# One product of a seven-product scheme in an earlier unit, and new places in the order for its kept sum, for the low-rank products and for the weights' sums

## The diff under test

The put-off unit `p` of the third pair (pair 2) had the products 4, 5 and 6, and its `o` unit the products 0 to 3; now `o` has 0, 1, 2, 3 and 5, and `p` has 4 and 6. Product 5 goes on adding into the bank in which the sum after product 3 lies, so that sum is first copied to `kept` (`u2_out`). Product 4's start value (`u2`) is copied from there into its bank, and both this copy and the choice of the bank are put 2.9 and 1.9 quarters ahead of the `p` unit. The left factors are made in the order of the steps; for the fourth pair their sums have other times. The low-rank product that follows the last product comes one quarter later. The weights' sums (`t1` to `t4`) come two quarters later after their loads and their stores 1.8 quarters, and the second pair starts one quarter later.

```diff
-          x1=2.2, low=4.0, out=0.6,
+          x1=2.2, low=4.0, low_end=5.0, out=0.6, c22=0.2,
...
 LEFT_AT = (dict(s3=-9, s2=-3, s1=2.6, s4=6.6, op=(-8, -6, -2, 4.4, 8.4, 12.4, 16.4)),
-           dict(s3=-9, s2=-1, s1=2.6, s4=6.6, op=(-7.6, -3.6, 0.4, 4.4, 8.4, 12.4, 16.4)))
+           dict(s3=-9, s2=3.4, s1=4.6, s4=7.6, op=(-7.6, -3.6, -0.4, 4.4, 8.4, 12.4, 16.4)))
...
     if kind == "p":
-        return range(4, len(OPS))
-    return range(4 if pair == 2 else len(OPS))
+        return 4, 6
+    return (0, 1, 2, 3, 5) if pair == 2 else range(len(OPS))
...
-        for at, pair in ((0, 0), (28, 1)):
+        for at, pair in ((0, 0), (29, 1)):
             self.right_factors(pair, at, 14)
...
+            elif unit[0] == "p":
+
+                for tp in range(2):
+                    self.at(QUARTERS * self.first_step[unit], tp - 2.9, lambda unit=unit, tp=tp: self.kept_sum(unit[1], unit[2], tp))
...
             for i, stage in enumerate(("t1", "t2", "t3", "t4")):
-                self.at(start + apart * c, 6 + 0.8 * i, lambda c=c, stage=stage: self.add(stage, pair, c))
-            self.at(start + apart * c, 9.7, lambda c=c: stores(c))
+                self.at(start + apart * c, 8 + 0.8 * i, lambda c=c, stage=stage: self.add(stage, pair, c))
+            self.at(start + apart * c, 11.5, lambda c=c: stores(c))
...
+        elif pair == 3:
+            self.kept_before[blk, pair] = "u2", (self.op[blk, 2, 4], 1)
...
-        for m in range(len(OPS)):
-            self.at(start, when["op"][m], lambda m=m: self.add("op_hi", self.op[blk, pair, m]))
-            self.at(start, when["op"][m] + 0.8, lambda m=m: rest(m))
+        order = sorted(range(len(OPS)), key=lambda m: self.op[blk, pair, m])
+        for at, m in zip(when["op"], order):
+            self.at(start, at, lambda m=m: self.add("op_hi", self.op[blk, pair, m]))
+            self.at(start, at + 0.8, lambda m=m: rest(m))
...
-        if m == 4 and op[3] < k - 1:
-
-            self.add("u2", k, 0)
-            self.later(1.9, lambda: self.add("u2", k, 1))
+        apart = op[4] > op[5]
...
             elif m == 4:
-                self.main("mm", (k, 2 * tp), ("c12", (op[6], tp)))
+                if not apart:
+                    self.main("mm", (k, 2 * tp), ("c12", (op[6], tp)))
...
-            elif m == 3 and op[4] == k + 1:
-                self.later(AT["out"], lambda tp=tp: self.add("u2", op[4], tp))
+            elif m == 3:
+                self.later(AT["out"], lambda tp=tp: self.add("u2_out", k, tp) if apart else self.add("u2", op[4], tp))
             elif m == 4:
-                self.later(AT["out"], lambda tp=tp: self.add("c22", k, tp))
+                self.later(AT["c22"] if apart else AT["out"], lambda tp=tp: self.add("c22", k, tp))
...
-            self.later(AT["low"], lambda: self.low_rank(blk, (hi if m == 5 else lo)[0] // 2))
+            self.later(AT["low"] if m == 5 else AT["low_end"], lambda: self.low_rank(blk, (hi if m == 5 else lo)[0] // 2))
...
+    def kept_sum(self, blk, pair, tp):
+        k = self.op[blk, pair, 4]
+        self.main("mm", (k, 2 * tp), ("c12", (self.op[blk, pair, 6], tp)))
+        self.add("u2", k, tp)
...
                         elif m == 5:
+                            if o_step(blk, pair, 4) > k:
+                                w.wait_ge("u2_out", o_step(blk, pair, 3), tp)
                             bank = bank_of("v1_in", o_step(blk, pair, 3), tp)
...
+                elif stage == "u2_out":
+                    k, tp = key
+                    w.wait_ge("mm", k, 2 * tp + 1)
+                    w.wait_ge("v1_in", k, tp)
+                    copy(kept[:, 0, tp, :], bank_of("v1_in", k, tp)[:, :], "u2_out")
                 elif stage == "u2":
...
-                    w.wait_ge("mm", before, 2 * tp + 1)
                     emptied, of = order.main_before["mm", (k, 2 * tp)]
                     w.wait_ge(emptied, *of)
-                    copy(bank_of("mm", k, 2 * tp)[:, :], bank_of("v1_in", before, tp)[:, :], "u2")
+                    if o_step(blk, pair, 5) < k:
+                        w.wait_ge("u2_out", before, tp)
+                        copy(bank_of("mm", k, 2 * tp)[:, :], kept[:, 0, tp, :], "u2")
+                    else:
+                        w.wait_ge("mm", before, 2 * tp + 1)
+                        copy(bank_of("mm", k, 2 * tp)[:, :], bank_of("v1_in", before, tp)[:, :], "u2")
```

## What the kernel has to compute

```python
x = x + attn(cond(x, cond_weights, itok_B_0_15), Wq, Wk, Wv, Wo, ...)   # 32 heads, 8 KV heads, width 128
x = x + ffn(cond2(x, weight, bias, lora_a, lora_b, scaling, itok_B_1_7), W_base, ...)
# the end of attn:
out = jnp.einsum('bkgqs,bksd->bkgqd', attn, v)
out = out.reshape(b, H, s, HD).transpose(0, 2, 1, 3).reshape(b, s, H * HD)
return out @ Wo.T
```

## Baseline

| | |
|---|---|
| time, median of 3 runs | 2450.15 us (2449.34 to 2452.37) |
| profiled execution: its own time / span | 2451.36 us / 2449.5 us |
| TensorE matmul (PE), busy | 2389.1 us, 98% |
| VectorE (DVE), busy | 1717.5 us, 70% |
| ScalarE (ACT), busy | 1322.7 us, 54% |
| GpSimd (POOL), busy | 244.6 us, 10% |
| mean granted clock of TensorE | 0.992 |
| chain that ended last, by engine | PE 92%, DVE 4%, issue 1%, DMA 1%, ACT 1% |

### One profiled run, no edit

The page is one execution under the profiler, slowest core; times in us unless marked ns, Lnnn a source line. Parts: engine busy times, 40 slices in busy tenths (PEclk is TensorE's granted clock), DMA queues, the critical chain, the costliest instruction groups (busy, mean ns, idle before and its releaser), DMA issues.

```text
span 2449.5 us, 32848 instructions
## 1 busy us (share of the span) xinstructions
PE 2389.1 (98%) x11676; PEld 1981.6 (81%) x11676; DVE 1717.5 (70%) x2766; ACT 1322.7 (54%) x3265; POOL 244.6 (10%) x272
## 2 busy tenths in 40 slices
PE   7989999999999999999999999999999999999998
PEld 5877788888788888888788888888788888888787
DVE  5547968786845777777854777777774686868682
ACT  3235646465624656566633666665643575756560
POOL 0101000001021101010011101010010101000101
PEclk8989999999999999999999999999999999999999
DMA  5356453632632242424344242423254242424250
GB/s 207 121 192 238 160 201 138 222 122 86 204 116 96 78 146 75 150 71 137 112 159 145 69 155 69 155 70 103 87 191 138 69 138 87 135 89 131 68 198 35
DMA packets 88437, 316.13 MB, mean 129 GB/s; under 512 B 12716, under 2 KB 13228, under 8 KB 87124
## 3 DMA queue, kind: packets, MB, share of 16 engines
q1 hardware_dynamic: 70292, 247.14, 29.8%
q10 hardware_dynamic: 10944, 37.54, 4.1%
q0 software_dynamic: 7040, 29.36, 3.3%
HBM read 282.54 MB, written 31.46 MB: 128 GB/s over the span
## 4 chain that ended last, share of the span: by engine, by line
PE 92%; DVE 4%; issue 1%; DMA 1%; ACT 1%; ACTq 0%; POOL 0%; DVEq 0%; POOLq 0%
PE main L950 78%; PE pv_bank L1134 3%; PE qt_bank L1099 3%; PE s_bank L1115 2%; PE s_bank L1116 2%; PE pt_bank L1123 1%; PE pt_bank L950 1%; DVE ring L1399 1%; PE s_bank L950 1%; PE qt_bank L950 1%; DMA sums<-in_wo 1%; DVE acc L1402 0%; DMA t_scratch<-sums 0%; ACT prob L1295 0%; PE qt_bank L1038 0%
## 5 line engine op out<-in xcount | busy, mean ns | idle before, releaser
L950 PE MATMUL main<-ring,act_hi 128*128 128x512 f32 x3584 | 1151.5, 402 | 0.0
L950 PEld LDWEIGHTS main<-ring,act_hi 128*128 128x128 f32 x3584 | 643.1, 189 | 111.4
L950 PE MATMUL main<-ring,act_lo 128*128 128x512 f32 x1792 | 703.3, 392 | 0.0
L950 PE MATMUL main<-ring,lefts 128*128 128x512 f32 x2688 | 626.2, 391 | 12.3 <-ACT main L1145 12.3
L1399 DVE TENSOR_TENSOR ring<-raw,ring 128x1024 fp32r<-128x1024 f32 x448 | 548.7, 1228 | 71.1 <-ACT ring L1145 69.1
L950 PEld LDWEIGHTS main<-ring,lefts 128*128 128x128 f32 x2688 | 501.1, 188 | 117.5 <-ACT main L1145 14.9
L1145 ACT ACTIVATE ring<-raw 128x1024 fp32r<-128x1024 f32 x448 | 472.2, 1056 | 218.4 <-PE main L950 213.6
L950 PEld LDWEIGHTS main<-ring,act_lo 128*128 128x128 f32 x1792 | 337.6, 188 | 74.6
L1720 POOL TENSOR_TENSOR rstd<-mean,half 128x4 f32<-128x4 f32 (+1 forms) x192 | 174.5, 909 | 1619.3 <-DVE mean L1509 1619.3
L1295 ACT ACTIVATE prob<-score,peak 128x64 f32<-128x64 f32 x512 | 136.6, 337 | 172.1 <-DVE peak L1564 172.1
L1267 ACT ACTIVATE sq<-main 128x128 f32<-128x128 f32 x640 | 168.1, 276 | 62.6 <-PE main L950 60.2
(11 more groups left out here) (141 smaller groups left out, 2347.9 us busy)
## 6 DMA issues: line engine op xcount, KB each, us to landing
raw<-in_wq SPq DMA_DIRECT2D x128, 512.0 KB, 4.1
raw<-t_scratch SPq DMA_DIRECT2D x128, 512.0 KB, 3.3
raw<-in_wo SPq DMA_DIRECT2D x96, 512.0 KB, 3.3
raw<-in_wkv SPq DMA_DIRECT2D x64, 512.0 KB, 3.7
sums<-in_wo ACTq DMA_DIRECT2D x32, 512.0 KB, 6.8
t_scratch<-sums ACTq DMA_DIRECT2D x32, 512.0 KB, 3.7
raw<-f_scratch SPq DMA_DIRECT2D x32, 512.0 KB, 4.8
acc<-in_x POOLq DMA_DIRECT2D x16, 512.0 KB, 3.6
```

The source lines that it names most:

```text
L950: mm = eng.matmul(bank, a, b, start=start and n == 0 and m == 0, stop=stop and n == len(terms) - 1 and m == 2, skip_group_check=further)
```

## Forecast, written ahead of the run

TensorE was taken to bound the kernel, busy 98% of the span. From 2450 us, 10 us for the kept sum's waits and 5 us for block 0 were taken off, giving 2435 us, range 2427 to 2444.

## Measured

About level: a run takes 0.38% less time than it did.

The changed kernel takes 2441.29 us (median of 6 runs, 2440.80 to 2441.86). The kernel before, run beside it, takes 2450.65 us (6 runs, 2447.98 to 2452.37). The ratio is 0.9962, with a 95% interval of 0.9952 to 0.9972: 9.4 us faster. The profiled execution has a span of 2440.1 us.

What follows compares the result with a forecast made beforehand.

Steps and rivals of the forecast that it cites:

- TensorE's remaining waits: Whole kernel: TensorE is busy 98% of the span, so a gain can only come from its remaining waits.
- The kept sum: Short unit, two waits per block, 12.3 us in all: nearly all goes, counted as 10 us; VectorE may return 0.5 per block.
- Block 0: Start of block 0: later weight sums remove waits, TensorE some 9 us earlier, but only about 5 us is kept.
- 6.3 us for the key's low half: Start of block 0: VectorE's first weight sum stands ahead of the key; two quarters later, 5 to 6 us come back.
- 2.7 us for scaled queries: Block 0, second pair: the wait has the same cause as the key's, and mostly goes too.
- the second pair's late stores: Block 0: stores start 2.8 quarters later, ScalarE blocks about 5 us, TensorE gets back only about 5 of 9 us.
- The price of the other side: Late stores block ScalarE 10 us, new 3 us waits per block in third pair and short unit: 2456 us; slower 0.04.

## Looking back

### Why the range held, and where the sum was off

**What happened.** The change made the kernel 9.4 us faster (ratio 0.9962, 0.9952 to 0.9972). About two thirds, 1.55 us in each of four blocks, come from the short put-off unit, where two waits for the copies of the kept sum went. The rest, about 3.3 us by the traces, comes from the places of the weights' sums in block 0. The forecast was 2435 us, 2427 to 2444, and 2441.29 us lies in it. But both of its gains were put too high, 10 us for the 6.2 and 5 us for the 3.3, and the range held them because it was 17 us wide.

**TensorE's remaining waits decide: right.** It is busy 98% of the span before and after, and where the two traces move apart in block 0 or at a short unit, it is at a wait or in a stretch at the lower clock next to one.

**The kept sum was put at 10 us of its 12.3: too much; it gave 6.2.** The mechanism was right, since no such wait is left. But the prediction let VectorE give back 0.5 us per block, and it gave back about 1.5: TensorE arrived earlier and waited up to 1.75 us for the last step's scaled queries. The rows before could have warned of it. The second copy waited for VectorE's scaling, and the products behind it come to the same queue. The two parts of the change that act here are also not additive. With the first copy alone put ahead of the exponents' split in the kernel before, a block became 1.8 us shorter, although the second wait of 1.6 us stayed. With the moved product but the copies at their old places, it became 1.2 us shorter, although the first wait stayed. Both together gave 1.55. The moved product, its eight copies to SBUF and the long lead were thus not needed for this gain: the one moved copy had 2443.97 us, 6.0 us below the kernel before.

**What limits the short unit now.** It is VectorE's queue, where its work follows without a gap. Putting the fourth pair's `s3` behind the scaling left the time as it was (2441.45 us) and moved the wait to the probabilities. Doing only an eighth of that sum, at the place that it has in the changed kernel, also did nothing (2440.79 us), because VectorE then waited 0.84 us for ScalarE. Both together gave 3.9 us (2437.36 us).

**Block 0 was put at 5 us; it gave 3.3 by the traces.** The prediction added two waits that would go, 6.3 us for the key's low half and 2.7 us for scaled queries, to a lead of 9 us, and took 4 of it off for the second pair's late stores. Both waits went. But the half clock around them and a third wait of 2.34 us, which it did not count, went too, and the lead reached 14.1 us. The late stores held ScalarE as foretold (idle 2.84 us, a wait of 3.47 us on TensorE), and with another wait of 1.40 us and two stretches at the half clock 7.5 us were lost, not 4. So the 6.6 us left there are near the forecast 5 partly by luck, as the gain was put 5.1 us too low and the loss 3.5. What the prediction left out is that the same two quarters apply to the third and fourth pairs. Their sums now stand ahead of scaled queries, and each costs 3.6 us over eight query steps, most of it in waits of up to 1.56 us. With the sums of these two pairs alone at the old places the kernel took 2436.58 us, 4.7 us less. The Trainium skill, page "TensorE: Matmul & The Clock Gate", section "Architectural detail: the array is 16× 32×32, not 1× 128×128", calls ScalarE and VectorE strict first in, first out; the trace agrees, with the 2.84 us idle of ScalarE for one left factor while the exponents stood ready behind it.

**The price of the other side does not come out.** It was put at 2456 us, from ScalarE blocked for 10 us and new waits of 3 us in each of four blocks. That is 2450 + 10 + 12 = 2472 us, or 2462 with the 10 us for the kept sum taken off. The 10 us are also no block: they are the time from the stores' issue (257.21) to the left factor (266.94), and ScalarE was idle for the stores for 0.88 us of it.

**What stays open.** The medians put the net worth of the sums' places at only 1.3 us (2442.57 us with all of them as before), while the profiled executions differ by 4.4 us. The runs of the kernel before and of that one are 4 to 6 us apart from each other, those of the changed kernel 1 us; where this spread arises is not shown. So 3.3 us is what two traces show, and 1 to 4 us what the runs bear out. Nor was every part of the change run by itself: the left factors' other times for the fourth pair were never put back alone.

### What to carry to other kernels

When a wait of the limiting engine is removed, price the gain up to the next engine that is already full behind it: here waits of 3.07 us per block went, and 1.55 us came back as time. Before a structural change, try the smallest move that lets the waited-for instruction run ahead of its neighbour in the queue. And a shift that pays at one place is to be applied only there: the same two quarters gave a lead of 8.6 us at the first pair's sums and cost 4.7 us at those of the last two.

### What the runs showed of the hardware

A wait of TensorE can cost more than its length. Around and behind the 6.3 us wait the granted clock was 0.59 over 14 us, and without the wait it was 1.00. TensorE worked again from 166.96 on, and was busy for 10.14 of the 13.60 us from 163.5 to 177.1, all of them at 0.50. The length of a wait does not tell whether the clock falls. In the changed kernel, waits of 0.61 and 1.56 us within six microseconds were followed by 0.73 over 4 us. In the run that moved only the fourth pair's `s3`, waits of 0.56 and 1.59 us at the same place were followed by none (1.00). Nor did the clock fall in the short units, with waits of 1.46 and 1.61 us within seven microseconds before (1.00 over 610 to 630 us) and 1.75 us after. What decides it is not shown.

At the full clock a wait costs a little more than its length, too. With the first copy early in the kernel before, one wait of 1.46 us went in each short unit and no other changed by more than 0.02 us, and TensorE was ahead by 1.77 us at the product behind it.
